# Two layers of attention and FFN: bias as three bf16 rows, loads moved and split, small copies moved from ScalarE to VectorE

## What was changed

- Output phases: the bias of each layer is split once into three bf16 rows, and a bf16 matmul of three rows adds it; output weights are loaded near the end of the attention phase; layer one's FFN output stays in SBUF; layer one's result is written to DRAM in the following norm phase; the loads of a chunk have semaphores of their own, and layer two's FFN output is loaded from ScalarE's queue.
- Projection: its weights and selection matrices are loaded in the constants phase and in the output phase of layer one.
- Layer two's attention: batches of 2, then 84 of 6, then 4 and 2 (before 4, 84 of 6, 4); relu and the copies of a tile stand on VectorE, between the units; the powers are shared 1296, 160 and 592 columns (before 1328, 192 and 528) among ScalarE, VectorE and GpSimd; GpSimd finishes one half of a batch before it starts the other.

```diff
+        self.ones_rows = sb("ones_rows", [P, P])
+        self.ones_row = self.ones_rows[0:1]
+        self.ones3 = self.ones_rows[32:35].bitcast(BF16)[:, 0:P]
         self.b1_tiles = sb("b1_tiles", [FT, P])
-        self.b2_row = sb("b2_row", [1, D])
+        self.rows = sb("rows", [P, D])
+        self.b2_row = self.rows[0:1]
+        self.bo3 = self.rows[32:35].bitcast(BF16).rearrange("p (l d) -> p l d", l=2)
         self.small = sb("small", [P, 8, NT])
         self.den = sb("den", [P, 2, KT])
+        self.woT = self.q_stack[0][:, :].bitcast(F32)[:, 0:KD * D].rearrange("p (k d) -> p k d", k=KD)
+        self.wqk = self.k_stack[0][:, :].bitcast(F32).rearrange("p (k n) -> p k n", k=KD)
+        self.wvg = self.k_stack[1][:, :].bitcast(F32)
+        self.sels = self.q_stack[1][:, :].bitcast(F32)[:, 0:P + NCOL]
...
+def load_projection(sp, m, io, L, loaded):
+
+    vg_w = 2 * D if L == 0 else D
+    sp.dma_start(m.wqk, io[f"wqk{L}"].rearrange("(k p) n -> p k n", p=P)).then_inc(loaded, 16)
+    sp.dma_start(m.wvg[:, 0:KD * vg_w].rearrange("p (k n) -> p k n", k=KD),
+                 io[f"wvg{L}"].rearrange("(k p) n -> p k n", p=P)).then_inc(loaded, 16)
+    sp.dma_start(m.sels[:, 0:NCOL], io["sel"]).then_inc(loaded, 16)
+    sp.dma_start(m.sels[:, NCOL:NCOL + P], io["selT"]).then_inc(loaded, 16)
+    return 64
...
+            for L in range(2):
+                sp.dma_start(bo[:, L * D:(L + 1) * D], io[f"bo{L}"]).then_inc(s_bo, 16)
             loads = load_weights(sp, m, io, 0, s_w)
             sp.dma_start(m.ident[:, :], io["ident"]).then_inc(s_ident, 16)
+            qkv_loads = load_projection(sp, m, io, 0, s_qkv)
+            sp.wait_ge(s_parts, 1)
+            for a in range(3):
+                sp.dma_start(m.bo3[a:a + 1], parts[:, a, :].rearrange("o (l d) -> o l d", l=2)).then_inc(s_bo3, 16)
             sp.wait_ge(s_ident, 16)
             sp.wait_ge(s_w, loads)
+            sp.wait_ge(s_qkv, qkv_loads)
+            sp.wait_ge(s_bo3, 48)
 
         @block.vector
         def _(dve):
+            link = Chain(dve, s_split)
             nc.vector.memset(m.ones_row[:, :], 1.0).then_inc(s_set, 1)
+            nc.vector.memset(m.ones3, 1.0).then_inc(s_set, 1)
             for b in range(B):
                 nc.vector.memset(m.v_tile[b][:, :, DH:DH + 1], 1.0).then_inc(s_set, 1)
                 nc.vector.memset(m.v_tile[b][:, :, DH + 1:VW], 0.0).then_inc(s_set, 1)
-
-                nc.vector.memset(m.q_stack[b][ROWS:P, :], 1.0).then_inc(s_set, 1)
-                nc.vector.memset(m.k_stack[b][ROWS:P, :], 1.0).then_inc(s_set, 1)
-            dve.wait_ge(s_set, 1 + 4 * B)
+            dve.wait_ge(s_bo, 32)
+            split_parts(nc, link, bo, parts, rest).then_inc(s_parts, 1)
+            dve.wait_ge(s_set, 2 + 2 * B)
...
+            else:
+                sp.dma_start(io["x1_store"].rearrange("(t p) d -> p t d", p=P), x_sb).then_inc(s_st, 16)
+                sp.wait_ge(s_st, 16)
 
         @block.vector
         def _(dve):
             link = Chain(dve, s_dve)
             for r in range(norms):
-                src, dst = (x_sb, x_sb) if r == 0 else (x_sb, x2_sb)
+                src, dst = (x_sb, x_sb) if r < norms - 1 else (x_sb, x2_sb)
...
-    wqk = m.area(0, KD, 2 * D)
-    wvg = m.area(1024, KD, vg_w)
+    wqk = m.wqk
+    wvg = m.wvg[:, 0:KD * vg_w].rearrange("p (k n) -> p k n", k=KD)
...
+        if L == 0:
+            @block.gpsimd
+            def _(pool):
+                pool.wait_ge(s_proj, NQK * TB)
+                pool.wait_ge(s_vps, NQK * TB)
+                pool.wait_ge(s_nm, TB + 1)
+                for stack in m.q_stack + m.k_stack:
+                    nc.gpsimd.memset(stack[ROWS:P, :], 1.0).then_inc(s_ones, 1)
+                pool.wait_ge(s_ones, 2 * B)
+
...
-                    if not first:
-                        store(2 * h + b - 2)
             pairs(sp, head)
-            for n in range(2 * HEADS - 2, 2 * HEADS):
-                store(n)
-            sp.wait_ge(s_yst, 16 * 2 * HEADS)
+            sp.wait_ge(s_qk, 2 * KT * (2 * HEADS - 1))
+            sp.dma_start(m.woT, io["woT"].rearrange("(k p) n -> p k n", p=P)).then_inc(s_wo, 16)
+            sp.wait_ge(s_wo, 16)
...
-            act.wait_ge(s_yst, 16 * n)
-            nc.scalar.activation(m.ffn_out[:, :], m.psM[0][:, 0:D], ACT.Copy).then_inc(s_yo, 1)
+            nc.scalar.activation(y_sb[:, bass.ds(n, 1), :], m.psM[0][:, 0:D].unsqueeze(1), ACT.Copy).then_inc(s_yo, 1)
...
-    sizes = [4] + [BATCH] * ((TOTAL - 8) // BATCH) + [4]
+    sizes = [2] + [BATCH] * ((TOTAL - 8) // BATCH) + [4, 2]
     starts = [sum(sizes[:j]) for j in range(len(sizes) + 1)]
     NB = len(sizes)
     TILES = 2 * HEADS
-    ACT_POW, DVE_POW = 1328, 1520
+    ACT_POW, DVE_POW = 1296, 1456
     STEPS = 5
...
-                    ffn_part(i)
...
+            def relu(n, k):
+                if k == 0 and n > 0:
+                    dve.wait_ge(s_yps, n)
+                g = 1 - k
+                dve.wait_ge(s_h, 2 * n + k + 1)
+                nc.vector.tensor_scalar(m.hidden[:, 4 * g:4 * g + 4, :],
+                                        m.psM[g][:, :].rearrange("p (f t) -> p f t", f=4), 0.0, None, ALU.max)\
+                    .then_inc(s_r, 1)
+
+            def ffn_out(n):
+                dve.wait_ge(s_yps, n + 1)
+                if n > 0:
+                    dve.wait_ge(s_yst, 16 * n)
+                nc.vector.tensor_copy(m.ffn_out[:, :], m.psM[0][:, 0:D]).then_inc(s_yo, 1)
+
+            def out_copy(n):
+                dve.wait_ge(s_pv, KT * (n + 1))
+                if n > 0:
+                    dve.wait_ge(s_ot, n)
+                nc.vector.tensor_copy(m.head_outT[:, :], m.psO[n % B][:, :]).then_inc(s_o, 1)
...
+                units = range(starts[i + 1], starts[i + 2]) if i + 1 < NB else []
+                tiles = [n for n in range(TILES) if last_batch[n - 1] + 2 == i]
+                for at in range(max(len(units), 4)):
+                    if at < len(units):
+                        clip_and_square(units[at])
+                    for n in range(TILES):
+                        if at == 0 and last_batch[n - 1] + 3 == i:
+                            ffn_out(n)
+                        if at == 1 and last_batch[n] + 1 == i:
+                            out_copy(n)
+                    for n in tiles:
+                        if at == 2:
+                            relu(n, 0)
+                        if at == max(len(units), 4) - 1:
+                            relu(n, 1)
                 if i < NB:
                     powers(i)
 
...
-                parts = [cosine(j, p, size)[:, :, DVE_POW:T] for p, size in thirds(j)]
-                for c, part in enumerate(parts):
-                    pool.wait_ge(s_at, 2 * j + c + 1)
+                for c, (p, size) in enumerate(thirds(j)):
+                    part = cosine(j, p, size)[:, :, DVE_POW:T]
+                    chunk = 2 * j + c
+                    pool.wait_ge(s_at, chunk + 1)
                     nc.gpsimd.tensor_scalar(part, part, 2.0 / PI, 0.5, ALU.mult, ALU.add).then_inc(s_pp, 1)
-                for i in range(2, 2 * STEPS):
-                    pool.wait_ge(s_pp, 2 * STEPS * j + i - 1)
-                    nc.gpsimd.tensor_tensor(parts[i % 2], parts[i % 2], parts[i % 2], ALU.mult).then_inc(s_pp, 1)
+                    for i in range(1, STEPS):
+                        pool.wait_ge(s_pp, STEPS * chunk + i)
+                        nc.gpsimd.tensor_tensor(part, part, part, ALU.mult).then_inc(s_pp, 1)
...
-    woT = m.hidden[:, 0:4, :].rearrange("p (k a) b -> p k (a b)", k=KD)
-    bo = m.ffn_out[0:1, :]
+    gated = m.gated if L == 0 else xn_sb
...
-            sp.dma_start(woT, io["woT"].rearrange("(k p) n -> p k n", p=P)).then_inc(s_w, 16)
-            sp.dma_start(bo, io["bo"]).then_inc(s_w, 16)
             for c in range(CH):
                 t = slice(2 * CP * c, 2 * CP * (c + 1))
-                sp.dma_start(g_sb[:, t, :], io["y_store"].rearrange("t p d -> p t d")[:, t, :]).then_inc(s_load[c], 16)
-                if L == 0:
-                    sp.dma_start(xn_sb[:, t, :], io["xn_store"][:, t, :]).then_inc(s_load[c], 16)
-                else:
-                    sp.dma_start(m.gated[:, t, :], io["o_store"][:, t, :]).then_inc(s_load[c], 16)
-                sp.dma_start(x_sb[:, t, :], x_view[:, t, :]).then_inc(s_load[c], 16)
-            next_loads = load_weights(sp, m, io, 1, s_next) if L == 0 else 0
-            for c in range(CH):
-                t = slice(2 * CP * c, 2 * CP * (c + 1))
-                sp.wait_ge(s_x, CP * (c + 1))
-                sp.dma_start(out_view[:, t, :], x_sb[:, t, :]).then_inc(s_st, 16)
-            sp.wait_ge(s_st, 16 * CH)
+                first = io["xn_store"] if L == 0 else io["o_store"]
+                sp.dma_start(xn_sb[:, t, :], first[:, t, :]).then_inc(s_al[c], 16)
+                sp.dma_start(x_sb[:, t, :], x_view[:, t, :]).then_inc(s_xl[c], 16)
             if L == 0:
```

(86 more changed lines are left out.)

2 lines of the change are left out of this document (removed).

## The computation

```python
xn = layernorm(x)                                   # layer one
Q, K, V, G = split(layernorm(xn) @ W_in.T + b_in)
W = (1e-4 + dist(Q, K)) ** -2;  W = W / (1e-4 + W.sum(-1))
s = xn + (G * (W @ V)) @ W_out.T + b_out
x = x + s * silu(ffn0(xn))                          # relu squared, ternary weights

xn = layernorm(x)                                   # layer two
Q, K, V = l2norm(heads(xn @ Wq.T)), l2norm(heads(xn @ Wk.T)), heads(xn @ Wv.T)
W = maximum(1 - arccos(clip(Q @ K.T, -.999, .999)) / pi, 1e-6) ** 16
s = ((W / (W.sum(-1) + 1e-6)) @ V) @ Wo.T + bo
x = x + s * silu(ffn1(xn))                          # relu, ternary weights
```

## Where the time went without the edit

| what | before |
|---|---|
| device time, median of 3 runs | 7092.47 us (7086.46 to 7092.47) |
| profiled execution: time, span | 7085.08 us, 7083.3 us |
| busy share of VectorE, ScalarE, TensorE, GpSimd | 94%, 92%, 58%, 45% |
| 3300 to 7000 us (layer two's attention): VectorE, ScalarE, GpSimd busy | 3612.29, 3637.92, 1899.00 of 3700 us |
| there, per tile on ScalarE: copy of the heads, copy of the FFN's sum | 574 ns, 363 ns |
| output phase of layer one, layer two | about 2440 to 2540 us, 7000 to 7084 us |
| DMA in 7000 to 7020 us: mean busy share of the 16 engines, rate | 0.74, 253 GB/s |

### One profiled run, no edit

How to read it: one execution, slowest core, us unless ns; L and a number is a source line. 1 busy time by engine, 2 the same in 40 slices (tenths; PEclk the granted TensorE clock), 3 DMA queues, 4 the chain that set the end, 5 groups by cost and what they waited for, 6 DMA issues and landing times. The chain is left out here.

```text
span 7083.3 us, 55850 instructions
## 1 busy us (share of the span) xinstructions
PE 4078.3 (58%) x17232; PEld 1387.0 (20%) x17232; DVE 6681.2 (94%) x5995; ACT 6503.4 (92%) x3866; POOL 3153.4 (45%) x1408
## 2 busy tenths in 40 slices
PE   5777677777776675444444454544544544554445
PEld 3222222222222242111111111111111111211113
DVE  7899999999999857999999999999999999999995
ACT  3699999999999735999999999999999999999995
POOL 0244444444444301545545455454554545455452
PEclk8888988889889887565565566655666565656657
DMA  3100000000000232000000000000000000000002
GB/s 128 55 17 14 18 13 18 17 14 18 12 18 17 69 107 71 12 8 9 8 15 8 8 14 9 14 8 9 14 8 8 10 13 8 14 9 8 14 3 100
DMA packets 247526, 165.84 MB, mean 23 GB/s; under 512 B 149326, under 2 KB 231145, under 8 KB 245946
## 3 DMA queue, kind: packets, MB, share of 16 engines
q1 hardware_dynamic: 247354, 163.71, 8.2%
HBM read 99.94 MB, written 63.70 MB: 23 GB/s over the span
## 5 line engine op out<-in xcount | busy, mean ns | idle before, releaser
L1036 PE MATMUL psS<-q_stack,k_stack 96*128 96x512 bf16 x2048 | 1006.8, 596 | 1679.4 <-DVE work L1185 1618.1
L1242 POOL TENSOR_TENSOR work<-work 128x1584 f32<-128x1584 f32 (+1 forms) x688 | 1908.4, 2810 | 6.9
L715 POOL TENSOR_SCALAR work<-work 128x2048 f32<-128x2048 f32 x512 | 970.7, 1896 | 1451.2 <-DVE work L918 1196.6
L1239 POOL TENSOR_SCALAR work<-work 128x1584 f32<-128x1584 f32 (+1 forms) x172 | 261.6, 1521 | 2379.9 <-ACT work L1155 2379.9
L1180 DVE TENSOR_SCALAR work<-psS 128x1024 f32<-128x1024 f32 x1024 | 1206.0, 1219 | 74.2 <-PE psS L1036 48.7
L906 DVE SCALAR_TENSOR_TENSOR work<-work,psS 128x1024 f32<-128x1024 f32 x1024 | 1217.6, 1215 | 43.8 <-ACT work L865 43.8
L1185 DVE TENSOR_TENSOR work<-psS,work 128x1024 f32<-128x1024 f32 x1024 | 1201.3, 1215 | 0.0
L865 ACT ACTIVATE work<-psS 128x1024 f32<-128x1024 f32 x1024 | 1156.4, 1130 | 48.8 <-PE psS L733 48.2
L1191 DVE SCALAR_TENSOR_TENSOR work<-work 128x2048 f32<-128x2048 f32 x512 | 1139.8, 2283 | 32.8 <-ACT work L1151 32.2
L733 PE MATMUL psS<-q_stack,k_stack 102*128 102x512 bf16 x2048 | 706.6, 431 | 655.8 <-DVE work L906 623.4
L880 ACT ACTIVATE work<-work 128x2048 f32<-128x2048 f32 x512 | 1034.3, 2020 | 3.0 <-POOL work L715 3.0
(11 more groups left out here) (140 smaller groups left out, 3962.4 us busy)
## 6 DMA issues: line engine op xcount, KB each, us to landing
qk_parts<-work SPq DMA_DIRECT2D x64, 384.0 KB, 3.2
q_stack<-qk_parts SPq DMA_DIRECT2D x384, 64.0 KB, 2.3
k_stack<-qk_parts SPq DMA_DIRECT2D x384, 64.0 KB, 2.3
xT_store<-work SPq DMA_DIRECT2D x2, 4096.0 KB, 17.4
ffn_in<-xT_store SPq DMA_DIRECT2D x64, 128.0 KB, 2.5
y_store<-ffn_out SPq DMA_DIRECT2D x64, 128.0 KB, 2.2
work<-y_store SPq DMA_DIRECT2D x8, 1024.0 KB, 13.5
work<-in_x SPq DMA_DIRECT2D x1, 4096.0 KB, 14.3
```

The lines of the kernel that those rows point to most:

```text
L715: nc.gpsimd.tensor_scalar(slot, slot, F32_MAX, 0.0, ALU.min, ALU.max).then_inc(s_m, 1)
L1036: last = nc.tensor.matmul(m.psS[half][:, q * 512:(q + 1) * 512], m.k_stack[b][0:ROWS, kt * P:(kt + 1) * P], m.q_stack[b][0:ROWS, c:c + 512 ...
L1242: nc.gpsimd.tensor_tensor(parts[i % 2], parts[i % 2], parts[i % 2], ALU.mult).then_inc(s_pp, 1)
```

## Measured

New time over old: 0.9888, so faster.

| | before | after |
|---|---|---|
| device time, median | 7089.47 us | 7008.03 us (7006.53 to 7012.41) |
| ratio, 95% interval | | 0.9888 [0.9873, 0.9904] |
| profiled execution: time, span | 7085.08 us, 7083.3 us | 7006.62 us, 7004.8 us |
| busy share of VectorE, ScalarE, TensorE, GpSimd | 94%, 92%, 58%, 45% | 95%, 92%, 59%, 49% |

A forecast was written before the change was run, and what follows sets the result against it. VectorE and ScalarE together were taken to bound layer two's attention, TensorE the output phases once their data are there. Terms of 73 us outside the attention, 25 and 5 in it gave 6989 us, 8 times in 10 between 6935 and 7040.

The forecast's parts named there:

- ScalarE less loaded, VectorE the limit, 0.3 us a batch: Layer two's attention: VectorE remains the limit after operations move from ScalarE; 0.3 us a batch gained, 25 us in all.
- The feared stop at the relus themselves: Layer two's attention: VectorE's relus or copies waiting for TensorE stop both engines; 4 us a tile, 128 us; slower 0.04.
- 5 us from shorter end batches: Layer two's attention: the shorter last batches give perhaps 5 us.
- 16 us from the store of layer one's result: Layer one's output phase: moving the result's store into the norm phase gives back about 16 us.
- 12 us from the FFN output staying in SBUF: Layer one's output phase: keeping the FFN output in SBUF gives back about 12 us.
- 14.5 us for the bias in each layer: Both output phases: bf16 bias matmuls take 5.3 us instead of 19.8 in f32; 14.5 us less a layer, 29 in all.
- 6 us from an earlier start of layer two's output: Layer two's output phase: it starts earlier by perhaps 6 us.
- 9.8 us from the projection's loads: Layer two's projection: its wait of 9.8 us for its last constant load goes.
- constants and first projection at zero: Constants phase and first projection: set at zero together.
- the steps outside of the attention, 73 us: Sum of store, FFN output, bias, earlier output start and projection load: 12 + 16 + 29 + 6 + 10 = 73 us.

## Review

### Why the prediction was right in direction and too large in size

**The main cause.** Half of the gain, 40 us, is in layer two's attention, where VectorE and ScalarE hand each batch back and forth; the other 38 us lie outside of it, 23 of them in layer one's output phase. Three edits make the 40 us together: relu and copies moved from ScalarE to VectorE, fewer columns of the powers on both, and GpSimd finishing one half of a batch before the other. With the copies put back on ScalarE the kernel took 7037.3 us, with the old shares 7036.1, with both 7040.1, against 7008.0 with the whole change: without either one nearly all that the two give is gone. With only GpSimd's old order put back it took 7140.9 us, 54.5 us more than the kernel before, measured beside it. Mean pitch of a batch, from one sigmoid table load to the next:

| relu and copies on | columns of ScalarE, VectorE, GpSimd | order on GpSimd | mean pitch, us |
|---|---|---|---|
| ScalarE | 1328, 192, 528 | halves alternate (before) | 49.34 |
| ScalarE | 1328, 192, 528 | one half, then the other | 49.25 |
| ScalarE | 1296, 160, 592 | one half, then the other | 49.17 |
| VectorE | 1328, 192, 528 | one half, then the other | 49.18 |
| VectorE | 1296, 160, 592 | one half, then the other (the change) | 48.88 |
| VectorE | 1296, 160, 592 | halves alternate | 50.37 |

A kernel with the attention of the change and parts of the output phases as before has 48.88 again. The order acts through VectorE's two affine operations of a batch. While GpSimd squares, they stretch: 986 ns on average before, 546 ns at the same 576 columns with GpSimd in its new order; 1632 and 670 ns at 480 columns with GpSimd's 592 columns in the old and the new order. The Trainium skill, "SBUF — State Buffer", section "Who interferes with whom", has a rule for this: VectorE in a 2-port mode, which a `tensor_scalar` can enter, shares a port pair with GpSimd, and whichever starts second is blocked for the other's whole instruction. The trace agrees: in one batch with the old order the second of the two began at 5079.80 us, after GpSimd's last squaring had begun (5079.49); the squaring ended at 5082.72, and the operation at 5083.06. In a batch of the changed kernel in which GpSimd had finished ahead of them, the pair took 0.87 us. TensorE is not the way by which the order acts: from 3500 to 6800 us VectorE waited for scores 30.5 us with the old order and 30.9 with the new, while ScalarE waited for VectorE at its arctangents 109.0 us and 16.5.

**ScalarE less loaded, VectorE the limit, 0.3 us a batch.** The prediction added the loads of each engine and took VectorE for the limit of all batches. That step failed, as mean loads hide two kinds of batch. In 51 of 81 the pitch is 48.1 us; ScalarE runs through, idle for 0.3 us, and is the limit. In the 30 with a tile's relus the pitch is 50.2 us on average. There VectorE waits for scores that stand behind the FFN's matmuls, and ScalarE for VectorE's last unit; in one such batch of the changed kernel (49.87 us), on TensorE, VectorE and ScalarE:

```profile
5047.69 1.91 PE L1116 MATMUL psM<-ffn_in,w1T 128*128 128x128 f32 x8
5049.54 2.07 PE L1119 MATMUL psM<-ident,b_tiles 8*128 8x512 f32 x2
5051.54 1.89 PE L1074 MATMUL psS<-q_stack,k_stack 96*128 96x512 bf16 x4
```

```profile
5052.68 2.35 DVE L1185 TENSOR_SCALAR work<-psS 128x1024 f32<-128x1024 f32 x2 [1.26 <-PE psS L1074]
```

```profile
5057.33 1.91 ACT L1157 ACTIVATE work<-work 128x2048 f32<-128x2048 f32 x1 [1.66 <-DVE work L1190]
```

The last of these waits, 1.66 us, is most of the 1.8 us by which this batch is longer. The feared stop at the relus themselves, 4 us a tile for VectorE waiting for TensorE, did not come: from 3500 to 6800 us they waited 3.5 us in all. The measured mean gain was 0.46 us a batch, 40 us in all against 25. The term was too small, and GpSimd's order, on which all of it depends, was left out of the sum.

**5 us from shorter end batches.** No gain can be told: with batches of 4, 84 of 6, and 4 the kernel took 7013.2 us (7002.0 to 7014.5), against 7008.0 (7006.5 to 7012.4). The medians are 5.2 us apart, but one kernel's runs differ by more.

**16 us from the store of layer one's result.** This step failed most. The prediction took a window of 20 us in which TensorE idles for the length of the store. But VectorE was busy in it for 12 us, and part of that was the next phase. The last addition of the output phase and the first operation of the next one before the change:

```profile
L1358 DVE TENSOR_TENSOR work<-work,w2T x16: 691/692/693, 2466.7 to 2520.4; 128x512 f32 x16
...
L210 DVE MEMSET work<- x1: 165/165/165, 2527.6 to 2527.6; 128x128 f32 x1
```

So only 7.2 us lay between the two, and 3.4 us are left: 3.8 us gained, as the first three quarters of the store had run beside the work and the last took 4.4 us to land.

**12 us from the FFN output staying in SBUF.** The number is about right: from the first transposes to the first addition on VectorE 21.0 us became 10.1. That the FFN output's place alone did it is not shown. In the kernel before, ScalarE's silu waited last for the chunk of x, 11.6 us, under a semaphore that all loads of a chunk shared, and the change also took these semaphores apart; no run separates the two.

**14.5 us for the bias in each layer.** The mechanism was right and the size was not: 8.3 us in layer one and 10.2 in layer two, measured by putting the f32 matmul back. The term was 19.8 us of busy time less 5.3. In the 19.8 the first two of layer one's 16 pairs ran at a granted clock of 0.50, the lower level of 1.2 GHz, after TensorE had idled for its data, and their f32 bias took 2.07 us each; at the granted clock of 1.00 that of a pair takes 1.12 us, and the three bf16 rows take 0.38. The bf16 bias took 6.6 us and not 5.3, as the matmuls of 417 ns from which that was scaled overlapped. From pair to pair layer two's additions came 2.74 us apart instead of 3.41, about 10 us in all. In layer one the second pair of the changed kernel still ran at 0.50 (its bias took 0.60 us), and with the f32 bias already at 1.00, so that less was gained.

**6 us from an earlier start of layer two's output.** Its first transposes do come 7.6 us sooner after the last head. But what follows lost it again: with the FFN output loaded from ScalarE's queue, ScalarE's first copy came 18.1 us after the first load, and with these loads on SyncE's queue 9.7 us. Of the 8.4 us between them 5.5 are the issue: ScalarE issues loads for 14.91 us, and its silu stands behind them when the first chunk of the FFN output has landed. The other 3.0 us are that chunk's later landing, 10.9 us after the first load instead of 7.9. The Trainium skill, "DMA: Bandwidth & Descriptors", section "Issuing engines are not separate DMA queues", says that issuing from several engines saves only issue time, since all share the same 16 DMA engines. The trace agrees: with two queues these stand at a mean share of 1.05 to 1.10 and 363 to 379 GB/s from 6938 to 6962 us, and with SyncE's alone before the change at 1.05 to 1.11 and 362 to 384 GB/s from 7010 to 7040 us.

**9.8 us from the projection's loads; constants and first projection at zero.** Weights, norm and the entry to the projection became 7.9 us shorter. The start up to layer one's first scores became 2.6 us longer. The projection's first 128x512 matmul comes 1.5 us sooner there, but from its last one to the first scores 4.0 us more pass. The change also moved four fills with ones from VectorE, in the constants phase, to GpSimd, at the end of the first projection. On GpSimd and on VectorE in the changed kernel:

```profile
228.89 3.54 POOL L676 MEMSET q_stack<- 32x2048 bf16 x2 [228.43 <-PEq L467]
232.37 4.11 POOL L676 MEMSET k_stack<- 32x2048 bf16 x2
```

```profile
229.16 3.55 DVE L439 CAST work<-work 128x512 bf16<-128x512 f32 x1
...
235.50 1.27 DVE L439 CAST work<-work 128x512 bf16<-128x512 f32 x1
```

Every such cast took 0.43 us in the kernel before, so that these two account for the 4.0 us. No run undid this move.

The forecast was 6989 us, between 6935 and 7040, and the measured 7008.0 lie 19 us above it. The sum of the steps outside of the attention, 73 us, came to 38; the attention, 30 with the end batches, came to 40. That these errors have opposite signs is luck; the total would have stayed within so wide a range without it. The store, the projection's loads and the FFN output in SBUF were not undone one by one, and what they gave is read from the traces of before and after alone.

### What to carry to other kernels

Where two engines run in lock step, read the spread of the batch pitch and not only mean loads: relieving one engine gives little until the batches that the other one bounds are relieved too, and here two edits that gave 2.8 and 4.0 us alone, within the spread of the runs, were worth 32 together. Before work is moved onto VectorE, look for what a neighbour such as GpSimd does to its single operations; a mean duration well above that of the same shape elsewhere (986 ns against 546) is the sign. Do not put loads on the queue of a compute engine that has work to start at once (5.5 us here), and measure a store's cost from the last result to the next phase's first operation.

### Not expected of the hardware

A VectorE `tensor_scalar` on 480 f32 columns in SBUF took 1632 ns on average where GpSimd's squarings ran into it and 670 ns where they mostly did not; GpSimd's order alone turned an 81 us gain into a 54.5 us loss. While GpSimd's fills with ones ran, a VectorE cast took 3.55 us instead of 0.43. Issuing four loads of 1 MB each held ScalarE for 14.91 us while SyncE's queue was loading as well.
